# A two-branch transformer block on eight cores: ScalarE's normalisation one hook later, four buffers for angle tables, and additions on VectorE and sums on TensorE in another order

**Profile.** The page is one execution under the profiler, slowest core; times in us unless marked ns, Lnnn a source line. Parts: engine busy times, 40 slices in busy tenths (PEclk is TensorE's granted clock), DMA queues, the critical chain, the costliest instruction groups (busy, mean ns, idle before and its releaser), DMA issues.

```text
span 2994.9 us, 40549 instructions; the slowest of 8 cores (2972.0 to 2994.9 us)
## 1 busy us (share of the span) xinstructions
PE 2905.1 (97%) x13504; PEld 1320.3 (44%) x13504; DVE 1822.1 (61%) x2637; ACT 910.5 (30%) x1220; POOL 254.5 (8%) x480
## 2 busy tenths in 40 slices
PE   8999999999999999999889999999999999999999
PEld 4454444444444444444334444444444444444444
DVE  7465056676777776854544777777645466438336
ACT  3365433112243442233443434423323201210110
POOL 1000000000000000010000000000000000001000
PEclk8999999999999999999999999999999999999999
DMA  9678468776877777876877676686677989868954
GB/s 209 153 151 194 150 150 186 176 164 143 200 155 152 154 155 203 207 136 131 190 176 163 143 153 145 151 206 149 129 158 190 246 188 228 194 141 184 231 111 121
DMA packets 234666, 506.63 MB, mean 169 GB/s; under 512 B 16992, under 2 KB 114400, under 8 KB 230368
## 3 DMA queue, kind: packets, MB, share of 16 engines
q0 software_dynamic: 68544, 241.20, 47.3%
q1 hardware_dynamic: 156704, 210.40, 22.0%
q10 hardware_dynamic: 9216, 52.43, 5.4%
HBM read 616.17 MB, written 122.68 MB: 247 GB/s over the span
## 4 chain that ended last, share of the span: by engine, by line
PE 79%; DVE 8%; DMA 6%; issue 3%; ACT 2%; DVEq 0%; ACTq 0%; SPq 0%
PE ps L1072 63%; PE ps L1003 9%; PE ps L1028 6%; DVE ta L1738 2%; DMA ta<-spill_d 2%; ACT att L1260 1%; DMA spill_d<-stg 1%; DMA res_d<-att 1%; DMA ta<-ctxt_d 1%; ACT sc L1275 1%; DVE att L1671 1%; DVE ta L1711 1%; DMA trig_d<-ta 1%; DVE att L1668 1%; DMA att<-x_fm 0%
## 5 line engine op out<-in xcount | busy, mean ns | idle before, releaser
L1072 PE MATMUL ps<-ta,wr 128*128 128x512 bf16 x10304 | 2241.6, 380 | 34.0 <-DVE ta L1738 9.5
L1072 PEld LDWEIGHTS ps<-ta,wr 128*128 128x128 bf16 x10304 | 1007.0, 98 | 1261.8 <-issue 60.9
L1003 PE MATMUL ps<-wr 128*128 128x512 bf16 x2048 | 454.7, 383 | 32.6 <-DVE ta L1711 29.2
L1003 PEld LDWEIGHTS ps<-wr 128*128 128x128 bf16 x2048 | 200.9, 99 | 282.9 <-issue 52.6
L1343 ACT ACTIVATE stg<-ps,cst 128x512 bf16<-128x512 f32 x168 | 114.1, 687 | 512.7 <-DVE ps L1862 262.1
L895 POOL DMA_DIRECT2D wr<-h_t x256 | 135.4, 530 | 1439.1 <-PE ps L1072 1203.4
L1825 DVE TENSOR_TENSOR sc<-ps,sc 128x512 f32<-128x512 f32 x96 | 66.3, 691 | 256.2 <-PE ps L1072 240.1
L1711 DVE SCALAR_TENSOR_TENSOR ta<-ps,cst,sc 128x512 bf16<-128x512 f32 x128 | 92.3, 748 | 200.0 <-ACT sc L1275 122.9
L1870 DVE TENSOR_TENSOR ps<-ps,sc 128x512 f32<-128x512 f32 x96 | 67.0, 698 | 200.3 <-PE ps L1072 200.2
L1333 ACT ACTIVATE sc<-ps 128x512 f32<-128x512 f32 x96 | 56.7, 591 | 430.0 <-PE ps L1072 430.0
L1028 PE MATMUL ps<-wr 128*128 128x512 bf16 x768 | 166.1, 379 | 0.0
(11 more groups left out here) (151 smaller groups left out, 1737.5 us busy)
## 6 DMA issues: line engine op xcount, KB each, us to landing
wr<-h_t POOLq DMA_DIRECT2D x256, 512.0 KB, 8.1
wr<-w_t POOLq DMA_DIRECT2D x96, 512.0 KB, 8.7
spill_d<-stg SPq DMA_DIRECT2D x68, 512.0 KB, 11.6
wr<-fw_t POOLq DMA_DIRECT2D x64, 512.0 KB, 7.5
ta<-spill_d ACTq DMA_DIRECT2D x32, 896.0 KB, 13.0
ctx_d<-att SPq DMA_DIRECT2D x32, 512.0 KB, 7.9
att<-ctx_d SPq DMA_DIRECT2D x32, 512.0 KB, 7.6
ctxt_d<-att SPq DMA_DIRECT2D x32, 512.0 KB, 6.3
```

The costliest lines, as they stand in the source:

```text
L1003: ins = tensor.matmul(psum[2 * q + which][:, 0:C], ring_w(item, 8 * which + k), xn_mov(s, k, half), start=(k == 0), stop=(k == 7))
L1072: ins = tensor.matmul(psum[bank][:, 0:C], ring_w(item, k), ta(slot, k), start=(start and i == 0), stop=(i == nk - 1), skip_group_check=not ...
```

**Starting point.**

| what | value |
|---|---|
| median of the runs | 3002.7 us |
| the profiled execution, its own time | 2996.49 us |
| its span (slowest core) | 2994.9 us |
| spans of the eight cores | 2972.0 to 2994.9 us |
| granted clock of the cores, mean | 0.991 to 0.995 |
| TensorE busy | 2905.1 us (97%) |
| VectorE busy | 1822.1 us (61%) |
| ScalarE busy | 910.5 us (30%) |
| GpSimd busy | 254.5 us (8%) |

**Reference program.**

```python
def attn(x):                                   # D = 1024, S = 4096, B = 4
    magnitude = sigmoid(x @ W_mag.T + b_mag) * 5.0
    phi = random_phases * position * 0.01
    mem_r = cumsum(magnitude * x * cos(phi)); mem_i = cumsum(magnitude * x * sin(phi))
    mr, mi = mem_r / sqrt(cumsum(magnitude) + 1e-8), mem_i / sqrt(cumsum(magnitude) + 1e-8)
    phi_q = phi + x @ W_q.T + b_q
    rr = mr * cos(phi_q) + mi * sin(phi_q); ri = mi * cos(phi_q) - mr * sin(phi_q)
    context = concatenate([x * cos(phi), x * sin(phi), rr, ri])       # 4096 wide
    h = gelu((layernorm(context) * ln_g + ln_b) @ W1.T + b1)           # 2048 wide
    return x + h @ W2.T + b2
def ffn(x):                                    # hidden width 4096
    h = silu((x @ w1.T) * s1) * ((x @ w2.T) * s2)
    h = gelu((h @ h1.T) * h1s); h = gelu((h @ h2.T) * h2s)
    return (h @ w3.T) * s3
xn = layernorm(x)
out = x + attn(xn) + ffn(xn)
```

**Patch.** The lists of hook steps get two derived lists. `LATER` is what ScalarE takes: `norm` one hook behind VectorE everywhere, and `mida` and `midb` one hook behind it in the second `fw` stage. `SUMS` is what TensorE takes: column sums of `midc` one hook later as before, but two hooks later in the second `fw` stage. The normalisation gets three load buffers for two, and the tables of sine and cosine four for two. At the start TensorE takes the sums of the fourth x tile ahead of `fw`, and ScalarE computes the first two reciprocal deviations earlier. At the end of `h1`, `h2` and `w1` VectorE makes the last c21 and c12 ahead of the two loaded parts of T1; at the start of `w1` it makes the weight sums S4, S1 and S2 ahead of T4.

```diff
     assert len(_seq) <= len(_free[t]), (t, len(_seq), len(_free[t]))
+FW1 = hooks_of(("fw", 1))
+LATER = [[] for _ in range(NH + 2)]
+SUMS = [[] for _ in range(NH + 2)]
+for _i in range(NH):
+    for _step in JOBS[_i]:
+        lag = _step[0] == "norm" or _i in FW1 and _step[0] in ("mida", "midb")
+        LATER[_i + (1 if lag else 0)].append(_step)
+        if _step[0] in ("la", "midc"):
+            SUMS[_i + (2 if _i in FW1 else 1)].append(_step)
 JOBS[HOOK[("w1", 0), 4, 0]] += [("part", 0)]
...
     ld_e = {q: sem("ld_e_" + q) for q in ("B11", "B12", "B21", "B22")}
-    ld_r, ld_l, ld_mg, ld_n = sems("ld_r", NRING), sems("ld_l", 2), sems("ld_mg", 2), sems("ld_n", 2)
+    ld_r, ld_l, ld_mg, ld_n = sems("ld_r", NRING), sems("ld_l", 2), sems("ld_mg", 2), sems("ld_n", 3)
     ld_mx, ld_mq, ld_nm = sem("ld_mx"), sem("ld_mq"), sem("ld_nm")
     st_res, st_xn, st_xp, st_ctx, st_mr = sem("st_res"), sem("st_xn"), sem("st_xp"), sem("st_ctx"), sem("st_mr")
-    st_trig, st_g, st_q, st_r = sems("st_trig", 2), sems("st_g", NG), sems("st_q", NQ), sems("st_r", NRING)
+    st_trig, st_g, st_q, st_r = sems("st_trig", 4), sems("st_g", NG), sems("st_q", NQ), sems("st_r", NRING)
     st_tf, st_n = sems("st_tf", 2), sems("st_n", 4)
...
     def n_raw(j):
-        return 1024 * (j % 2)
+        return (0, 1024, 7168)[j % 3]
+    def n_loads(t, j):
+        return 16 * ((6, 5, 5)[j % 3] * t + j // 3 + 1)
...
     def tr_cs(b, first, n):
-        o = (1 * 16 + 12 + 2 * (b % 2)) * C + first
+        o = ((1 + b % 4 // 2) * 16 + 12 + 2 * (b % 2)) * C + first
         return TA[:, o:o + n]
...
                            in_=ap(ctx_d, (t * 32 + j) * 128 * TT, [[TT, 128], [16 * 128 * TT, 2], [1, TT]])
-                           ).then_inc(ld_n[j % 2], 16)
+                           ).then_inc(ld_n[j % 3], 16)
...
         def hook(s, o, half):
+            for t, j in [z[1:] for z in LATER[HOOK[s, o, half]] if z[0] == "norm"]:
+                sync.wait_ge(a_nrm, 16 * t + j + 1)
+                store_norm(t, j)
+                if j + 3 < 16:
+                    load_raw(t, j + 3)
             for step in JOBS[HOOK[s, o, half]]:
...
                         sync.wait_ge(st_xp, 16 * 8)
-                        sync.wait_ge(st_trig[0], 64)
-                        sync.wait_ge(st_trig[1], 64)
+                        for par in range(4):
+                            sync.wait_ge(st_trig[par], 32)
                         load_lite(0)
...
                                    in_=tr_cs(i, 0, 2 * C)
-                                   ).then_inc(st_trig[i % 2], 16)
+                                   ).then_inc(st_trig[i % 4], 16)
                 elif kind == "lite" and step[2] == 1:
...
                         load_raw(t, 1)
-                elif kind == "norm":
-                    t, j = step[1], step[2]
-                    sync.wait_ge(a_nrm, 16 * t + j + 1)
-                    store_norm(t, j)
-                    if j + 2 < 16:
-                        load_raw(t, j + 2)
+                        load_raw(t, 2)
                 elif kind == "carry":
...
         def hook(s, o, half):
-            h = HOOK[s, o, half]
-            if h:
-                for step in JOBS[h - 1]:
-                    if step[0] == "la":
-                        ln(step[1])
-                    elif step[0] == "midc":
-                        mid_sum(step[1])
+            for step in SUMS[HOOK[s, o, half]]:
+                if step[0] == "la":
+                    ln(step[1])
+                else:
+                    mid_sum(step[1])
...
                     bank_left(2 * q + 1)
-                if t == 0 and i == 1:
-                    ln(3)
                 if t == 0:
...
             tensor.matmul(psum[0][:, 0:128], ONES, ONES, start=(i == 0), stop=(i == 63))
-        for k in range(3):
+        for k in range(4):
             ln(k)
...
         def hook(s, o, half):
-            for step in JOBS[HOOK[s, o, half]]:
+            for step in LATER[HOOK[s, o, half]]:
                 kind, i = step[0], step[1]
...
                 elif kind == "trig":
-                    par = i % 2
                     scalar.wait_ge(v_trig, i + 1)
-                    if i >= 2:
-                        scalar.wait_ge(st_trig[par], 16 * (i // 2))
+                    if i >= 4:
+                        scalar.wait_ge(st_trig[i % 4], 16)
                     n = tick(scalar.activation(out=tr_p(i), in_=tr_e(i), func=AF.Abs))
...
         square_x(1)
+        rstd(0)
         cast_x(2)
-        rstd(0)
         square_x(2)
+        rstd(1)
         cast_x(3)
-        rstd(1)
         square_x(3)
...
                 vector.wait_ge(ld_nm, 32 * (t + 1))
-            vector.wait_ge(ld_n[j % 2], 16 * (8 * t + j // 2 + 1))
+            vector.wait_ge(ld_n[j % 3], n_loads(t, j))
             raw = ap(ATTB, 2 * n_raw(j), [[ATTBP, 128], [TT, 2], [1, TT]])
...
                     if t == 0 and j == 12:
-                        vector.wait_ge(st_trig[0], 64)
-                        vector.wait_ge(st_trig[1], 64)
+                        for par in range(4):
+                            vector.wait_ge(st_trig[par], 32)
                     n1 = tick(vector.tensor_tensor(out=ta(3, j), in0=ta(6, j), in1=ta(0, j), op=ALU.subtract))
...
                     c12(u - 1, came)
+                if o == 0 and came and came[0] not in T_KIND:
+                    s4(u)
+                    s1_s2(u + 1, 128 * nk)
                 if o == 0 and came:
...
                         pair_sum(came, "T4")
-                s4(u)
+                if not (o == 0 and came and came[0] not in T_KIND):
+                    s4(u)
                 if o:
...
                         c12(u - 1)
-                    s1_s2(u + 1, 128 * nk)
+                    if not (o == 0 and came and came[0] not in T_KIND):
+                        s1_s2(u + 1, 128 * nk)
                     c11(u)
...
                     parts = range(1 if early else 0, 2)
+                    if not rkind:
+                        c21(u)
+                        c12(u)
                     if reload:
...
                     if not rkind:
-                        c21(u)
-                        c12(u)
                         pair_sum(s, "T1")
...
                         for p in parts:
```

**After the run.** Run time went down by 1.5%.

The kernel after is faster: the ratio of its runs to those of the kernel before is 0.985, with a 95% interval of 0.9807 to 0.9892. That is about 45 us of 3000, and less than 2%. In this comparison each kernel ran four times: 2955.03, 2955.32, 3259.42 and 3420.39 us after, 2997.9, 3002.7, 3083.45 and 3344.68 us before, with plain medians of 3107.37 and 3043.07 us. These medians don't compare the kernels, and the ratio goes by the two short executions of each, since in each of the two long ones of the kernel after one die had a lower granted clock (0.894 and 0.845, mean of the execution), while the cores of the other die took 2937 to 2952 us. The profiled execution took 2955.03 us, 41.5 us less than the profiled one before (2996.49).

What follows compares the result with a forecast made beforehand. The prediction took TensorE to bound the kernel, its standing and half-clock time being what can be won. Terms 21 + 10 + 9.5 + 1.5 + 3 - 0.6 = 44 us gave 3002.7 - 44 = 2958 us, range 2944 to 2975.

Steps and rivals of the forecast that it cites:

- ScalarE's normalisation one hook behind VectorE: Second fw stage: VectorE no longer waits 3.70 us each time for ScalarE's silu; 21 us back.
- The standing time of 21.9 us: Normalisation stretch of the second fw stage: TensorE stands 152.00 - 130.12 = 21.9 us; basis for expecting 21 us back.
- the expectation before that run: Two load buffers in the kernel after: second fw stage grows from 227 to 255-275 us, VectorE waiting for loads.
- The column sums: TensorE's sums waiting for VectorE cost 8.5 us; two hooks of distance give back 8, plus an estimated 2 of half clock.
- The angle tables: TensorE stands 7.04 us, then runs slowly; four buffers give back 7 and about 2.5 of clock, 9.5 us in the sum.
- the start: Kernel start: same work with one wait a little shorter; 1.5 us, a guess.
- The weight sums ahead of T4: In front of w1: TensorE released 3.89 us earlier, but u3 then comes later; 3 us gained.
- The T1 order: VectorE's T1 part, a trade: gains where the reload was late, losses where early; net -0.6 us.
- The two `w3` stages: Where c21 ran late because VectorE had waited for the reload, 2.1 us come back, twice.
- the 3 us loss in the first `h2`: Reload early (at 776.00): two parts of 2.03 us each move behind the last matmul; 3 us lost once.
- The predicted loss of 0.9 in each `w2`: Loaded parts of T1 move behind the last matmul where the reload was early; 0.9 us lost, twice in w2.
- 3002.7 - 44 = 2958 us: Whole kernel: the summed gain of 44 us taken off 3002.7 us, forecasting 2958 us.

**Why the prediction was right in its mechanism, and where its terms and its range missed.**

**The main cause.** The largest part of the gain, 23 of 45 us, comes from ScalarE's normalisation one hook behind VectorE. Put alone into the kernel before, with its third load buffer, it made the kernel faster by a ratio of 0.9923 (0.9889 to 0.9956), about 23 us, and shortened the second `fw` from 259.1 to 234.4 us. The whole change has 0.985 (0.9807 to 0.9892). In the traced core before, VectorE had waited 16 times, 59.8 us in all, for a silu that stood in ScalarE's program behind four operations which themselves waited for VectorE; after, it waited once. The prediction said so and put it at 21 us; the stage shows 24.7 (23.5 to 26.9 by core). The standing time of 21.9 us that it went by was a floor: the core that was read gained 23.5 us, and the others more. What makes up the rest is not shown.

**Lag or buffer.** A third load buffer alone, put into the kernel before, left the second `fw` at 259.5 us (259.1 without), so it was not the cause. The Trainium skill, Perfetto Trace Analysis, section Optimization Strategy, says that the same gap, repeated on the engine that should be saturated, can mean too little SBUF or PSUM, so too few buffers. Here TensorE stood 15 times, 21.9 us in sum, in the traced core before, and one more load buffer did nothing to it (16 times, 22.4 us): the measurement decides for the order of two programs. With the whole change and only two load buffers the second `fw` was as short (226.1 us for 227.0), but the second `h2` grew from 392.7 to 401.2 us, as there a late load stands right in front of what TensorE needs. The prediction counted nothing for the buffer, and the expectation before that run put its worth into `fw`; both were wrong.

**The column sums.** TensorE's sums two hooks later, with ScalarE's mid steps one hook later, were predicted to give back 10 us, 8 of standing and 2 of half clock. With both put back into the kernel after, the second `fw` grew by 7.3 us only. The wait of 8.5 us went, but one of 2.75 us for VectorE's product came, with 16 matmuls behind it that took 331 ns each for 216. All waits in the stage fell from 8.8 to 3.1 us, 5.7 for the 8 predicted, and the clock gave back an estimated 1.8 us. The mis-sized step is "two hooks of distance give back 8, and an estimated 2": VectorE's own mid step is as long as before, and TensorE meets it at the next product instead.

**The angle tables and the start.** Four buffers for the tables were predicted to give 9.5 us, the other order at the start 1.5. The 129th `fw` matmul started at 58.4 us before and 57.05 us after (median of four cores), which is 1.3 for the start: the first `fw` matmul comes 1.8 us later, as the fourth tile's sums stand ahead of it, and those sums are then out of its way. No run put the start alone back, but that matmul started at 58.4 to 58.8 us in the three kernels with the old start and at 56.6 to 57.65 in the five with the new. From there to the end of the stage it took 216.0 us before and 207.4 after, so 8.6 us are the tables'; with two table buffers put back into the kernel after, the first `fw` took 13.7 us more. Both terms hold; that of the tables depends on when one store lands. That store was issued right behind two loads of 1 MB, and ScalarE waited 5.7 to 18.8 us for it, by core and execution. By the Trainium skill, DMA: Bandwidth & Descriptors, section Issuing engines are not separate DMA queues, transfers of all issuing engines share the same 16 DMA engines and interleave. The trace agrees in so far as these were busy from 28 to 120 us, where the stores fall: the DMA share was 0.92 on the slowest core with two table buffers and 0.99 on that of the kernel after. That the loads held the store back is not shown by it, and no run here moved the store.

**The orders on VectorE.** The weight sums ahead of T4 were predicted at 3 us: the first `w1` gave 3.9 from before to after, and lost 3.2 when the order was put back. The 3.89 us wait became one of 1.5 us for u3, as the prediction had it. The T1 order (the last c21 and c12 ahead of the loaded parts) was predicted as a net loss of 0.6 us, and this step failed. From before to after the six stages behind it (`h2`, `w3` and `w2`, twice each) gave back 1.7 us in sum; with the old order put back into the kernel after they took 4.5 more. The two `w3` stages came out near the prediction (1.4 and 2.3 us for 2.1 each), though the second took 104.2 us for 101.5 also in a kernel that left this order alone. Wrong was the 3 us loss in the first `h2`: it was 1.6 us from before to after, and -0.2 with the old order put back, where the reload landed later and the old order was late too. The predicted loss of 0.9 in each `w2` came out at 0.7 in the last and was not there in the first. The prediction took the landing times of one core in one execution as fixed; they move by some us, and a later landing favours the new order.

**The sum, and the range.** The terms gave 44 us and 2958 us. The two short executions took 2955.03 and 2955.32 us, and the four cores' medians fell by 44.7 us. So the sum held, partly by luck, since errors cancelled: 3.7 too little for the normalisation, 2.7 too much for the column sums, 2 to 5 too little for T1, and about 2 us that the `h1` stages took more, within their scatter. What failed outright is the range as a forecast of the plain median. That was 3107.37 us, outside of 2944 to 2975, because two of four executions had one die at a granted clock below 0.9, as three of eight later executions of the kernel before had too. The step that failed is "3002.7 - 44 = 2958 us", with a range for the change alone: it takes the median of three executions as a fixed base and puts the clock of the dies at nothing, when one of the three, 3344.68 us, had already taken 342 us more than the median.

**What stays open.** The T1 order's worth, between 1.7 and 4.5 us, is about as large as the scatter of single traces, and no run had it alone. No run had the new start alone either, and none shows what lowers the clock of one die.

**What to carry to other kernels.**

When two engines work the same steps from one list, give the follower its own list, one step behind: here the follower's operations sat in front of what the leader needed next, and the regular 3.7 us wait looked like a lack of buffers, but a third load buffer alone changed nothing. A lag holds each buffer one step longer, so count the buffers again, and look for the price where the waiting engine has little slack, not where the step was slow. When an order trades waits against transfers, read the landing times on several cores first, since they can decide its sign. And a median of three or four executions is no fixed base when one of them took 11% longer: give a range for that too.

**What the runs showed that I had not expected.**

On core 7 of four kernels with two table buffers, ScalarE waited 12.34, 17.32, 18.36 and 18.33 us for the store of one small table (128 x 1024 bf16), and TensorE stood 6.02, 10.99, 12.03 and 12.01 us for it; with two table buffers put back into the kernel after, the first `fw` lost 13.7 us (median of four cores), half clock behind the wait included. And with two load buffers late loads cost next to nothing in the second `fw` (median 226.1 us for 227.0), although on one core VectorE waited for them 13 times, 34.4 us in sum, while in the second `h2` 8 waits, 45.6 us in sum, made the stage 8.5 us longer.
